# Block-wise turning of the attention output on DVE, a once-projected value bias and a residual summed by PE, in a two-layer cross-attention kernel

## The chip, the cores and the metric

The kernel runs on one core of a Trainium2 chip, all in fp32. The metric is the device time of one execution in microseconds (us). Engines: PE (TensorE), DVE (VectorE), ACT (ScalarE), POOL (GpSimd) and SP (SyncE, which here only issues DMAs). Every engine runs its own list of instructions in order and waits on semaphores.

## The reference, cut to what matters

Sixteen sequences of 128 tokens, width 128, go through two layers. H is 16 heads of width 8.

```python
# layer 0
t  = layer_norm(x, g1, be1)                       # queries, keys and values from t
p  = softmax(q @ k.T / sqrt(8) + mask)            # per head, 128 x 128
x2 = x + (p @ v) @ Wo.T + bo + (ctx @ Wg.T + bg)  # v = t @ Wv.T + bv
x3 = x2 + relu(layer_norm(x2) @ W1.T + b1) @ W2.T + b2
# layer 1
p  = softmax(q @ k.T / sqrt(8))                   # q from x3, k and v from ctx
y  = layer_norm(x3 + (p @ v) @ Wo1.T + bo1)       # v = ctx @ Wv1.T + bv1
```

## The kernel before, in words

**Batches and groups.** There are 32 batches n (16 sequences of layer 0, then 16 of layer 1) and 16 groups G of two batches, G = n // 2. Groups 0 to 7 are layer 0. The order of work is written out by hand: every engine has a function `early_step(n)` for n up to 20 and `late_step(n)` for n from 21 (`LATE`) to 31 (`LAST`), and then a tail. In a step, m = n // 2. Below, "odd step" and "even step" mean n odd or even.

**One batch.** Four units r of four heads each. `scores(n)` (PE, L234) writes four PSUM banks S; `scores_max(n, r)` (DVE, L740 or L742) takes the row maxima and copies to `t_sb`; `subtract(n, r)` (POOL, L928) subtracts them; `turn(n, r)` (PE, L273) transposes four 128x128 blocks, units 0, 2 and 3 into the single bank E, unit 1 into S0; `exps(n, r)` (ACT, L556) takes the exponential into `p_sb`. Units 2 and 3 are turned one step later. `values(n)` (PE, L251) multiplies with the values and with a column of ones, so that bank O holds the sums and the denominators with heads on partitions. Since three units share E, `turn(n, 0)` waits until `exps(n-1, 3)` has read E, and that waits for its place in ACT's list.

**The attention output.** `o_out` (ACT, L562) copies bank O to `oT`, `o_turn` (PE, L279) transposes it (two transposes), `normalise` (DVE, L751 and L753) divides by the denominators, `o_back` (PE, L284) transposes back, `a_out` (ACT, L569) copies to `aT` and adds the bias of V. After both batches of a group, `attn_out(G)` (PE, L421 and L422, in layer 1 L424) projects; `sum_x2` (DVE, L785) adds the residual; statistics, `rstd_of_b` (POOL), `norm_shift` (DVE) and `norm_b` follow.

**Other work in an odd step:** `v_project` (PE, L358 or L361, with the transposes of x3, L365, from n = 7 on), read by `v_out` (ACT, L642 and L646); `hidden_a` and `hidden_b` (PE, L374, L383). In an even step: `turn_xn`, `ff` (PE, L391), `qk` (PE, L343, L344), `turn_xn2`. From step 21 on most of this is gone, and a step is scores, turns, values and either `qk` or `v_project`. `scores(n+1)` waits until all four maxima of batch n are taken.

Of the kernel before, what the change touches and what calls it, by code (L numbers as in the profile page):

```python
# [13 lines left out]
EPS = 1e-5  # L14
# [8 lines left out]

NT, OW, VW = NH // 2, HD + 1, 32
# [9 lines left out]
def build(nc, x, ctxT, mask, w, vecs, rows, out):  # L34
    with ExitStack() as es:
# [10 lines left out]
        s_ident, s_zero, s_ones, s_og = sem("ident_made"), sem("kbd_zeroed"), sem("v_aug_set"), sem("bias_og_made")  # L46
# [4 lines left out]
        s_oT, s_oturn, s_rden = sem("o_in_sbuf"), sem("o_turned"), sem("sums_inverted")  # L51
        s_on, s_oback, s_aT = sem("o_normalised"), sem("o_turned_back"), sem("aT_in_sbuf")
        s_mb = sem("mask_bias_made")

# [13 lines left out]
        s_sub_last, s_OP_last, s_x2_last = sem("last_unit_subtracted"), sem("last_attn_out_ready"), sem("last_x2_made")  # L68
# [9 lines left out]
        bias_og = sb("bias_og", [128, 128])  # L78
        expo = sb("expo", [128, 2])
# [20 lines left out]
        oT = sb("oT", [128, NT * VW])  # L100
        rden = sb("rden", [128, NH])
        o_n = sb("o_n", [128, NH, HD])
# [42 lines left out]
        SUM_IN_D0 = NORM_IN_D0 = NG0 + 1  # L145
        sum_bank = lambda G: S_ps[2] if G == NG - 2 else D_ps[0] if G >= SUM_IN_D0 else D_ps[1]
        norm_at = lambda G: (O_ps if G >= NG - 4 else D_ps[0])[:, TG:2 * TG] if G >= NORM_IN_D0 else D_ps[1][:, 0:TG]
# [4 lines left out]
        out_bank = lambda n: S_ps[n - (LAST - 1)] if n >= LAST - 1 else O_ps  # L152

# [61 lines left out]
        def _(pe):  # L215
# [20 lines left out]

            def values(n, halves=(0, 1)):
# [6 lines left out]
                if 0 < n < LAST - 1:  # L244
                    pe.wait_ge(s_aT, n)
# [30 lines left out]
            def o_turn(n):  # L276
                pe.wait_ge(s_oT, n + 1)
                for c in range(2):
                    last = transpose(out_bank(n)[:, half(c)], oT[:, half(c)], ident[:])  # L279
                last.then_inc(s_oturn, 1)  # L280

            def o_back(n):
                pe.wait_ge(s_on, n + 1)
                transpose(out_bank(n)[:, half(0)], o_n[:, :, :].rearrange("p h d -> p (h d)"), ident[:]).then_inc(s_oback, 1)  # L284

            def turn_xn(G):

                pe.wait_ge(s_xn, G + 1)
                if G >= 3:
                    pe.wait_ge(s_x2, G - 2)  # L290
                for b in range(2):
                    last = transpose(D_ps[1][:, half(2 + b)], xn[:, half(b)], ident[:])
                last.then_inc(s_P1, 1)

            def turn_xn2(G):
# [5 lines left out]
                if NORM_IN_D0 <= G < NG - 4:  # L301
                    pe.wait_ge(s_x2, G + 2)
                    if any_group(G + 5):
                        pe.wait_ge(s_q, G + 5)
                elif G >= NG - 4:
                    pe.wait_ge(s_aT, LAST - 1)
                    pe.wait_ge(s_y, G - NG0)
# [4 lines left out]
            def turn_last(b):  # L312

                pe.wait_ge(s_xn_last, b + 1)
                transpose((E_ps, D_ps[1])[b][:, half(0)], xn[:, half(b)], ident[:]).then_inc(s_R2_last, 1)

            def qk(G):
# [17 lines left out]
                if G - 4 >= SUM_IN_D0:  # L335
                    pe.wait_ge(s_x2, G - 3)
# [57 lines left out]

            def attn_out(G):
                bank = sum_bank(G)
                if G >= SUM_IN_D0:

                    if G < NG - 2:
                        if any_group(G + 3):  # L400
                            pe.wait_ge(s_vaug, G + 4)
                        pe.wait_ge(s_x2, G)
                        if G - 2 >= NORM_IN_D0:
                            pe.wait_ge(s_y, G - 2 - NG0 + 1)
                    else:
                        pe.wait_ge(s_max, UN * N - 1)

                elif first_layer(G - 1):
                    pe.wait_ge(s_hTa, G)
                elif G > NG0:  # L410
                    pe.wait_ge(s_y, G - NG0)
                elif G == 0:
                    pe.wait_ge(s_tT, 3)
# [5 lines left out]
                for b in range(2):  # L419
                    if first_layer(G):  # L420
                        mm(bank[:, half(b)], cT[:, (2 * G + b) * S:(2 * G + b + 1) * S], W(W_G), start=True, stop=False)  # L421
                        last = mm(bank[:, half(b)], aT[:, G % 2, b], W(W_O), start=False, stop=True)  # L422
                    else:
# [3 lines left out]
            def attn_out_last(b):  # L427

                if b == 0:
                    pe.wait_ge(s_max, UN * N)  # L430
                else:
                    pe.wait_ge(s_x2, NG - 2)
                pe.wait_ge(s_aT, N - 1 + b)
                mm((S_ps[3], D_ps[0])[b][:, half(0)], aT[:, LAST_G % 2, b], W(W_O1), start=True, stop=True).then_inc(s_OP_last, 1)
# [8 lines left out]
            def early_step(n):  # L443
# [7 lines left out]
                if odd:  # L451
                    if n > 0:
                        v_project(m)
                else:
# [4 lines left out]
                    if n == 0:  # L459
                        keep_busy(14)  # L460
                    if first_layer(m - 3):
                        ff(m - 3, 0)
                if any_batch(n - 2):
                    o_turn(n - 2)
                if any_batch(n - 1):
                    turn(n - 1, 3)
                if odd and first_layer(m - 2):
                    hidden_a(m - 2)
                elif not odd and first_layer(m - 3):
                    ff(m - 3, 1)  # L470
                if any_batch(n - 2):
                    o_back(n - 2)
# [3 lines left out]
                if odd:  # L476
                    if first_layer(m - 2):
                        hidden_b(m - 2)
                    if any_group(m - 1):
                        attn_out(m - 1)  # L480
# [10 lines left out]
            def late_step(n):  # L491
# [3 lines left out]
                if n > LATE:  # L495
                    o_back(n - 3)
# [8 lines left out]
                if odd:  # L505
# [576 lines left out]
```

## Time and profile before

| what | us |
|---|---|
| median of 3 runs (lowest, highest) | 239.07 (238.85, 240.08) |
| profiled execution, its own time | 239.35 |
| its span in the profile | 237.6 |
| PE busy | 222.9 |
| POOL busy | 181.7 |
| DVE busy | 161.2 |
| ACT busy | 154.3 |

The profiled execution is 0.28 us above the median; 1.75 us of its time lie outside the span. Starts and lengths in the rows are us from the span's start. "[0.33 <-ACT p_sb]" behind a row is idle time of the engine before it and what ended it. A layer-0 or layer-1 matrix product appears as two matmul records, a transpose as one.

### The profile page before, as it was taken

The numbers are of one execution on the slowest core, as the hardware profiler recorded it, in microseconds if no ns is written. First come the engines' busy times: TensorE is split into PE (matmuls) and PEld (weight loads), VectorE is DVE, ScalarE is ACT, GpSimd is POOL, SyncE is SP. The second block draws the span as 40 slices with busy tenths as digits, with TensorE's granted clock in tenths as the row PEclk, the third lists the DMA queues.
The fourth block names the chain that finished last, engine by engine and source line by source line (L and its number), as shares of the span: only waits on it lengthen the run. The fifth ranks groups of instructions, "written<-read, shape, count | busy, mean of one in ns | idle before, by whom it ended". The sixth has DMA issues, their size and how long they took to land.

```text
span 237.6 us, 7483 instructions
## 1 busy us (share of the span) xinstructions
PE 222.9 (94%) x2424; PEld 174.0 (73%) x2424; DVE 161.2 (68%) x1260; ACT 154.3 (65%) x349; POOL 181.7 (76%) x233
## 2 busy tenths in 40 slices
PE   7978888999999999999999999999999999999862
PEld 7765565779887797878878788787677767776741
DVE  3276777667776687656766567667778887879572
ACT  2456656678767777677674776756666767767633
POOL 3779988968888888778876578576877978688851
PEclk9999999999999999999999999999999999999995
DMA  6502910000000000000000000000000101010002
GB/s 187 201 0 65 318 40 6 26 0 4 22 3 22 4 3 23 1 24 3 0 26 0 19 6 7 22 3 23 4 22 4 47 6 44 11 36 1 25 25 66
DMA packets 7670, 8.03 MB, mean 34 GB/s; under 512 B 1616, under 2 KB 6992, under 8 KB 7632
## 3 DMA queue, kind: packets, MB, share of 16 engines
q1 hardware_dynamic: 7344, 7.28, 9.3%
q8 instruction: 20, 0.33, 0.6%
q10 hardware_dynamic: 288, 0.27, 0.3%
q14 instruction: 18, 0.15, 0.2%
HBM read 4.53 MB, written 1.05 MB: 24 GB/s over the span
## 4 chain that ended last, share of the span: by engine, by line
PE 88%; DVE 4%; ACT 2%; issue 2%; POOL 2%; POOLq 0%; ACTq 0%; DVEq 0%
PE E L273 16%; PE S L234 14%; PE O L251 13%; PE D L391 6%; PE D L273 4%; PE S L273 4%; PE D L343 3%; PE O L439 3%; PE D L383 3%; PE D L374 3%; PE O L279 3%; PE D L344 3%; PE O L284 2%; DVE t_sb L740 2%; PE D L422 2%
## 5 line engine op out<-in xcount | busy, mean ns | idle before, releaser
L928 POOL TENSOR_TENSOR t_sb<-t_sb,mx 128x512 f32<-128x512 f32 x127 | 130.1, 1042 | 30.6 <-DVE t_sb L742 16.8
L556 ACT ACTIVATE p_sb<-E 128x512 f32<-128x512 f32 x85 | 50.8, 598 | 40.9 <-PE E L273 39.6
L740 DVE CUSTOM_DVE_ANT_0 t_sb<-S,mb 128x128 f32<-128x128 f32 x256 | 57.1, 285 | 25.4 <-PE S L234 25.4
L742 DVE TENSOR_SCALAR_CACHE_REDUCE t_sb<-S 128x128 f32<-128x128 f32 x256 | 56.1, 286 | 17.2 <-PE S L234 17.2
L273 PE MATMUL E<-ident,t_sb 128*128 128x128 f32 x340 | 52.7, 278 | 2.8 <-ACT p_sb L556 2.5
L273 PEld LDWEIGHTS E<-ident,t_sb 128*128 128x128 f32 x340 | 37.4, 141 | 21.8 <-issue 14.1
L234 PE MATMUL S<-kbd,q_sb 32*128 32x512 f32 x256 | 36.5, 639 | 0.0
L251 PE MATMUL O<-p_sb,v_aug 128*32 128x128 f32 x960 | 32.4, 276 | 0.0
L251 PEld LDWEIGHTS O<-p_sb,v_aug 128*32 128x32 f32 x960 | 24.4, 109 | 4.8 <-issue 3.3
L742 DVE DVE_READ_ACCUMULATOR t_sb<-S 128x1 f32 x256 | 21.2, 83 | 0.0
L740 DVE DVE_READ_ACCUMULATOR2_ANT mx<- 128x1 f32 x256 | 21.2, 83 | 0.0
L562 ACT ACTIVATE oT<-O 128x256 f32<-128x256 f32 x30 | 11.5, 384 | 8.9 <-PE O L251 8.9
L391 PE MATMUL D<-wT,hT 128*128 128x128 f32 x128 | 16.9, 275 | 0.0
L569 ACT ACTIVATE aT<-O,vec 128x128 f32<-128x128 f32 x30 | 10.9, 364 | 7.2 <-PE O L284 7.1
L391 PEld LDWEIGHTS D<-wT,hT 128*128 128x128 f32 x128 | 15.6, 192 | 0.0
L651 ACT ACTIVATE hT<-D,vec 128x256 f32<-128x256 f32 x32 | 13.7, 489 | 2.2 <-PE D L374 2.2
L234 PEld LDWEIGHTS S<-kbd,q_sb 32*128 32x128 f32 x256 | 10.0, 182 | 5.9 <-issue 5.4
L273 PE MATMUL D<-ident,t_sb 128*128 128x128 f32 x88 | 13.3, 274 | 0.0
L556 ACT ACTIVATE p_sb<-D 128x512 f32<-128x512 f32 x22 | 13.1, 596 | 0.0
L556 ACT ACTIVATE p_sb<-S 128x512 f32<-128x512 f32 x21 | 12.7, 604 | 0.0
L273 PE MATMUL S<-ident,t_sb 128*128 128x128 f32 x84 | 12.6, 273 | 0.0
L279 PE MATMUL O<-ident,oT 128*128 128x128 f32 x60 | 11.7, 276 | 0.8 <-ACT oT L562 0.8
(127 smaller groups left out, 366.0 us busy)
## 6 DMA issues: line engine op xcount, KB each, us to landing
kbd<-k_sb SPq DMA_DIRECT2D x60, 32.0 KB, 1.8
x_all<-in_x SPq DMA_DIRECT2D x8, 128.0 KB, 4.3
m_all<-in_mask SPq DMA_DIRECT2D x8, 128.0 KB, 4.4
cT<-in_ctxT SPq DMA_DIRECT2D x2, 512.0 KB, 5.5
out_dram<-y_out SPq DMA_DIRECT2D x7, 128.0 KB, 1.9
wT<-in_w SPq DMA_DIRECT2D x1, 640.0 KB, 5.6
rep<-in_rows ACTq DMA_DIRECT2D x1, 256.0 KB, 4.0
wT<-in_w SPq DMA_DIRECT2D x1, 256.0 KB, 3.0
```

Of the source, the lines that this page charges most:

```text
L234: mm(S_ps[r][:].rearrange("p (h k) -> p h k", h=UH), q_sb[tile, par, half(b)], kbd[tile, par, :, half(b)], start=True, stop=True).then_inc ...
L251: last = mm(out_bank(n)[VW * j:VW * (j + 1), half(xx)], pair[:, VW * y:VW * (y + 1)], p_sb[:, (UN * n + r) % RP, half(i)], start=(y == 0), ...
L273: last = transpose(turn_bank(n, r)[:, half(i)], t_sb[:, u % RT, i], ident[:])
L279: last = transpose(out_bank(n)[:, half(c)], oT[:, half(c)], ident[:])
L391: last = mm(D_ps[0][:, half(b)], hT[:, j, half(b)], W(W_2 + j), start=(j == 0), stop=(j == NJ - 1))
L556: A(p_sb[:, u % RP], turn_bank(n, r)[:], ACT.Exp).then_inc(s_exp, 1)
L562: A(oT[:], out_bank(n)[:, 0:NT * VW], ACT.Copy).then_inc(s_oT, 1)
L569: A(aT[:, G % 2, b], out_bank(n)[:, half(0)], ACT.Identity, bias=col(BV if first_layer(G) else BV1)).then_inc(s_aT, 1)
L651: last = A(hT[:, j0 + j], D_ps[bank][:, j * TG:(j + 1) * TG], ACT.Relu, bias=col(B1 + j0 + j))
L740: last = V.tensor_tensor_reduce(t, s, mb[:, n % 2], 1.0, -3.4e38, ALU.add, ALU.max, top)
L742: last = V.tensor_scalar(t, s, 1.0, None, ALU.mult, ALU.max, accum_out=top)
L928: G_.tensor_tensor(t, t, mx[:, u % RT].unsqueeze(2).to_broadcast([128, UH, S]), ALU.subtract).then_inc(s_sub, 1)
```

## The change

- **DVE turns in blocks.** `normalise` now reads bank O itself: a DVE transpose of 32x32 blocks (128x256, `o_t<-O`), the reciprocal, the product (its inputs `o_t` and `rden` now both lie in SBUF) and a second block transpose (128x128) that writes `aT`. `o_out`, `o_turn`, `o_back` and `a_out` are gone: 96 transposes of PE and 64 copies of ACT. The rows of Wo and Wo1 are laid out anew on the host.
- **Bias of V.** `project_bv` (PE, at n = 0 and n = 4) projects it once through Wo and Wo1, and DVE adds the result to the row biases (`add_bias`).
- **Places.** In early steps `normalise(n-2)` stands ahead of the maxima of batch n, on DVE. `attn_out(m-1)` moves from the end of an odd step to the place behind `turn(n-1, 2)`, and `v_project` moves behind `turn(n-1, 3)`. The sum of the residual and its statistics move from the next even step into the same odd step. The projections' bank is now the upper half of O, so `values` waits for `sum_x2`. In late steps `attn_out(m-2)` stands behind `values(n-2)`.
- **Last groups.** For groups 13, 14 and 15 PE adds the residual with a product with the identity, and statistics read PSUM; ACT instead of POOL normalises group 13.

```diff
             def normalise(n):
-                dve.wait_ge(s_oturn, n + 1)
-                if n > 0:
-                    dve.wait_ge(s_oback, n)
-                nv = out_bank(n)[:, 0:NT * VW].rearrange("p (t w) -> p t w", w=VW)[:, :, 0:2 * OW].rearrange("p t (y e) -> p t y e", e=OW)
+                G, b = divmod(n, 2)
+                dve.wait_ge(s_V, n + 1)
+                if late(n + 2) and b == 1 and LATE_SUM <= G - 1:
+
+                    dve.wait_ge(s_OP, G)
+                V.transpose(o_t[:].rearrange("p (q x e) -> p q x e", q=4, x=2),
+                            out_bank(n)[:, 0:NT * VW].rearrange("p (x q e) -> p q x e", x=2, q=4)).then_inc(s_oT, 1)
+                dve.wait_ge(s_oT, n + 1)
+                ov = o_t[:].rearrange("p (t w) -> p t w", w=VW)[:, :, 0:2 * OW].rearrange("p t (y e) -> p t y e", e=OW)
                 rv = rden[:].rearrange("p (t y) -> p t y", y=2)
-                V.reciprocal(rv, nv[:, :, :, HD]).then_inc(s_rden, 1)
+                V.reciprocal(rv, ov[:, :, :, HD]).then_inc(s_rden, 1)
                 dve.wait_ge(s_rden, n + 1)
...
+                dve.wait_ge(s_on, n + 1)
+                if G >= 2:
+                    dve.wait_ge(s_OP, G - 1)
+                V.transpose(aT[:, G % 2, b], o_n[:]).then_inc(s_aT, 1)
...
+            def project_bv(k):
+
+                pe.wait_ge((s_w_0, s_w_1)[k], 16)
+                pe.wait_ge(s_bv, k + 1)
+                if k == 1:
+                    pe.wait_ge(s_oT, 3)
+                mm(O_ps[:, half(2)], bv_wide[:, k], W((W_O, W_O1)[k]), start=True, stop=True).then_inc(s_bo, 1)
...
+            def residual_last(b):
+
+                if b == 0:
+                    pe.wait_ge(s_sub_last, 1)
+                else:
+                    pe.wait_ge(s_exp, UN * N)
+                mm(last_sum(b), ident[:], x3b_all[:, LAST_G - NG0, half(b)], start=True, stop=False)
...
@@ PE, tail
-            o_turn(LAST - 1)
-            attn_out(NG - 3)
-            o_back(LAST - 2)
+            attn_out(NG - 2)
             values(LAST, (0,))
-            o_back(LAST - 1)
+            residual_last(0)
             values(LAST, (1,))
-            attn_out(NG - 2)
+            residual_last(1)
             attn_out_last(0)
-            o_turn(LAST)
             turn_xn2(NG - 4)
-            o_back(LAST)
             attn_out_last(1)
...
@@ DVE, early_step
-                if not odd and any_group(m - 2):
-                    sum_x2(m - 2)
-                    stats_of_x2(m - 2)
...
+                if any_batch(n - 2):
+                    normalise(n - 2)
                 if any_batch(n):
                     scores_max(n, 0)
...
+                if odd and any_group(m - 1):
+                    sum_x2(m - 1)
+                    stats_of_x2(m - 1)
```

PE, behind the scores of an odd step (n = 19), in the kernel before. L273 is a unit's four transposes, L361 `v_project`, L365 the transposes of x3, L374 `hidden_a`; `attn_out` stands at the step's end:

```order
L273 MATMUL E<-ident,t_sb 128x128 x4
L361 MATMUL D<-wT,cT 128x128 x2
L365 MATMUL D<-ident,x 128x128 x2
L279 MATMUL O<-ident,oT 128x128 x2
L273 MATMUL E<-ident,t_sb 128x128 x4
L374 MATMUL D<-t2T,wT 128x256 x2
L284 MATMUL O<-ident,o_n 128x128
```

The same place after the change (for n up to 17 four products, L424 and L425, stand where L430 stands here). L291 is a unit's transposes, L369 and L373 `v_project` and the transposes of x3:

```order
L291 MATMUL E<-ident,t_sb 128x128 x4
L430 MATMUL O<-wT,aT 128x128 x2
L291 MATMUL E<-ident,t_sb 128x128 x4
L369 MATMUL D<-wT,cT 128x128 x2
L373 MATMUL D<-ident,x 128x128 x2
L382 MATMUL D<-t2T,wT 128x256 x2
L291 MATMUL E<-ident,t_sb 128x128 x4
L291 MATMUL S<-ident,t_sb 128x128 x4
```

`v_project` has moved from before the second E turn to behind it, and the attention output has come ahead of it.

ACT at the same place, before:

```order
L556 ACTIVATE p_sb<-E 128x512
L642 ACTIVATE v_aug<-D 128x32x8
L646 ACTIVATE x3T_all<-D 128x256
L556 ACTIVATE p_sb<-E 128x512
L651 ACTIVATE hT<-D,vec 128x256 x2
L569 ACTIVATE aT<-O,vec 128x128
```

and after:

```order
L631 ACTIVATE v_aug<-D 128x32x8
L635 ACTIVATE x3T_all<-D 128x256
L557 ACTIVATE p_sb<-E 128x512
L640 ACTIVATE hT<-D,vec 128x256 x2
L557 ACTIVATE p_sb<-E 128x512
L557 ACTIVATE p_sb<-S 128x512
```

ACT still reads `v_project`'s result (L631, L635) ahead of the second exponential from E; only `o_out` and `a_out` have left.

DVE, the attention output of one batch, before and after:

```order
L751 RECIPROCAL rden<-O 128x16
L753 TENSOR_TENSOR o_n<-O,rden 128x128
```

```order
L729 STREAM_TRANSPOSE o_t<-O 128x256
L734 RECIPROCAL rden<-o_t 128x16
L736 TENSOR_TENSOR o_n<-o_t,rden 128x128
L741 STREAM_TRANSPOSE aT<-o_n 128x128
```

The two instructions have become four that wait for each other; they stand ahead of the batch's sixteen maxima in early steps and behind them in late steps.

## Rows read from the trace of the kernel before

**Rows 1.** The page, busy time, share of the span and instructions by engine.

```profile
PE 222.9 (94%) x2424; PEld 174.0 (73%) x2424; DVE 161.2 (68%) x1260; ACT 154.3 (65%) x349; POOL 181.7 (76%) x233
```

**Rows 2.** Chain that ended last, share of the span by line.

```profile
by line: PE E L273 16.3%; PE S L234 14.0%; PE O L251 12.8%; PE D L391 6.0%; PE D L273 4.1%; PE S L273 3.9%; PE D L343 3.2%; PE O L439 3.2%; PE D L383 2.9%; PE D L374 2.9%; PE O L279 2.7%; PE D L344 2.7%; PE O L284 2.3%; issue 1.9%; DVE t_sb
```

**Rows 3.** Windows: us, busy by engine (instructions), granted clock, DMA share, GB/s.

```profile
100.00:120.00 20.00, 20.00 (x230) 16.28 (x227) 12.19 (x97) 14.11 (x33) 16.56 (x22) 1.00 0.03 10
```

**Rows 4.** Groups by line and shape: busy us, mean ns, idle before.

```profile
L928 POOL TENSOR_TENSOR t_sb<-t_sb,mx 128x512 f32<-128x512 f32 x127 | 130.1, 1042 | 30.6 <-DVE t_sb L742 16.8 <-DVE mx L740 11.4
...
L753 DVE TENSOR_TENSOR o_n<-O,rden 128x128 f32<-128x128 f32 x30 | 8.7, 291 | 1.0
...
L751 DVE RECIPROCAL rden<-O 128x16 f32<-128x16 f32 x30 | 7.6, 253 | 0.1
...
L785 DVE TENSOR_TENSOR x<-D,x_all 128x256 f32<-128x256 f32 x8 | 3.4, 425 | 11.2 <-PE D L422 11.2
```

**Rows 5.** Timeline of odd step 15: start us, length us, engine, line.

```profile
119.31 1.12 PE L234 MATMUL S<-kbd,q_sb 32*128 32x512 f32 x5
...
120.86 0.61 PE L361 MATMUL D<-wT,cT 128*128 128x128 f32 x4
...
121.06 0.60 ACT L556 ACTIVATE p_sb<-E 128x512 f32<-128x512 f32 x1 [1.24 <-PE E L273]
...
121.72 0.40 ACT L642 ACTIVATE v_aug<-D 128x256 f32<-128x256 f32 x1
...
121.80 0.63 PE L273 MATMUL E<-ident,t_sb 128*128 128x128 f32 x4
...
122.01 0.37 ACT L646 ACTIVATE x3T_all<-D 128x256 f32<-128x256 f32 x1
...
122.46 0.60 ACT L556 ACTIVATE p_sb<-E 128x512 f32<-128x512 f32 x1
...
123.24 0.60 PE L273 MATMUL E<-ident,t_sb 128*128 128x128 f32 x4
...
124.98 0.38 PE L421 MATMUL D<-wT,cT 128*128 128x128 f32 x2
...
125.96 1.08 PE L251 MATMUL O<-p_sb,v_aug 128*32 128x128 f32 x32
```

**Rows 6.** Timeline of even step 16, the same columns.

```profile
126.97 1.14 PE L234 MATMUL S<-kbd,q_sb 32*128 32x512 f32 x8
...
128.13 0.29 DVE L742 TENSOR_SCALAR_CACHE_REDUCE t_sb<-S 128x128 f32<-128x128 f32 x1 [0.83 <-PE S L234]
...
129.14 2.13 POOL L928 TENSOR_TENSOR t_sb<-t_sb,mx 128x512 f32<-128x512 f32 x2 [0.67 <-DVE t_sb L742]
...
131.52 0.60 PE L273 MATMUL S<-ident,t_sb 128*128 128x128 f32 x4
```

**Rows 7.** Timeline of the first steps, PE: step 1's turns of batch 0.

```profile
19.99 0.63 PE L273 MATMUL E<-ident,t_sb 128*128 128x128 f32 x4 [0.33 <-ACT p_sb L556]
21.40 0.63 PE L273 MATMUL E<-ident,t_sb 128*128 128x128 f32 x4 [0.78 <-ACT p_sb L556]
```

**Rows 8.** Timeline of late steps: start of step 21, and step 29.

```profile
162.64 1.14 PE L234 MATMUL S<-kbd,q_sb 32*128 32x512 f32 x8
...
206.44 1.14 PE L234 MATMUL S<-kbd,q_sb 32*128 32x512 f32 x8
...
207.60 0.29 DVE L742 TENSOR_SCALAR_CACHE_REDUCE t_sb<-S 128x128 f32<-128x128 f32 x1 [0.66 <-PE S L234]
...
210.98 0.25 DVE L751 RECIPROCAL rden<-O 128x16 f32<-128x16 f32 x1
```

**Rows 9.** Timeline of the end: last scores, last projection, last DVE instruction.

```profile
217.32 1.14 PE L234 MATMUL S<-kbd,q_sb 32*128 32x512 f32 x8
...
230.25 0.46 PE L434 MATMUL D<-wT,aT 128*128 128x128 f32 x2 [0.55 <-ACT aT L569]
...
234.19 0.55 DVE L832 TENSOR_SCALAR y_out<-O,vec 128x256 f32<-128x256 f32 x1 [1.00 <-PE O L309]
```

More of the change, by code:

```diff
@@ L274, in turn @@
                 last.then_inc(s_turn, 1)
[L276 to L284, printed above, removed]
             def turn_xn(G):
                 pe.wait_ge(s_xn, G + 1)
-                if G >= 3:
-                    pe.wait_ge(s_x2, G - 2)
+                if G >= 4:
+                    pe.wait_ge(s_hTa, G - 3)
                 for b in range(2):
@@ L422, in attn_out @@
                         last = mm(bank[:, half(b)], aT[:, G % 2, b], W(W_O), start=False, stop=True)
+                    elif G >= NG - 3:
+                        mm(bank[:, half(b)], ident[:], x3b_all[:, G - NG0, half(b)], start=True, stop=False)
+                        last = mm(bank[:, half(b)], aT[:, G % 2, b], W(W_O1), start=False, stop=True)
                     else:
@@ L451, in early_step @@
                 if odd:
-                    if n > 0:
-                        v_project(m)
+                    if any_group(m - 1):
+                        attn_out(m - 1)
                 else:
@@ L505, in late_step @@
                 if odd:
+                    if LATE_SUM <= m - 2:
+                        attn_out(m - 2)
                     if NORM_IN_D0 <= m - 4:
@@ L510, in late_step @@
                     qk(m + 1)
-                o_turn(n - 2)
                 turn(n, 0)
                 turn(n, 1)
-                if odd and SUM_IN_D0 <= m - 2 and n < LAST:
-                    attn_out(m - 2)
             for n in STEPS:
@@ L846, in k0_out, with spread_bv, add_bias @@
                                     ).then_inc(s_k0_dve, 1)
+            def spread_bv(k):
+                V.tensor_scalar(bv_wide[:, k], ident[:], 0.0, col((BV, BV1)[k]), ALU.mult, ALU.add).then_inc(s_bv, 1)
+            def add_bias(done, new, projected, row):
+                if projected:
+                    dve.wait_ge(s_bo, 1 if done == 1 else 2)
+                    V.tensor_tensor(new, O_ps[:, half(2)], row, ALU.add).then_inc(s_bsum, 1)
+                else:
+                    dve.wait_ge(s_bsum, done - 1)
+                    V.tensor_tensor(new, new, row, ALU.add).then_inc(s_bsum, 1)
             stats_of_x(0)
@@ L991, in early_step @@
                 m, odd = divmod(n, 2)
-                if odd and first_layer(m + 2) and m + 2 > 1:
-                    rstd_of_a(m + 2)
-                if not odd and any_group(m - 2):
-                    rstd_of_b(m - 2)
                 if any_batch(n):
@@ L998, in early_step @@
                     subtract(n, 1)
-                if not odd and first_layer(m - 2):
-                    biased_x2(m - 2)
+                if not odd and first_layer(m + 2) and m >= 0:
+                    rstd_of_a(m + 2)
+                if odd and any_group(m - 1):
+                    rstd_of_b(m - 1)
                 if any_batch(n):
```

254 lines of the change are left out of this document (113 added, 141 removed).

## The prediction

> **What bounds the kernel now.** I read the busy times first: PE is busy for 222.9 of 237.6 us, POOL for 181.7, DVE for 161.2 [rows 1]. The windows say that this is an average over stages: from 100 to 120 us PE is busy all the time, at a granted clock of 1.00, the upper of its two levels, 2.4 GHz [rows 3]. Then the chain that ended last, by line: it is PE nearly throughout, and the transposes that the change takes away hold 2.7% (L279) and 2.3% (L284) of it, 5.0% of 237.6 or 11.9 us [rows 2]. That is the most that their removal can give; it is given only where PE's next instruction is not waiting for something else. So the question is what comes second in each stage. The timeline of two steps shows two candidates close behind PE. In the odd step the second exponential out of bank E runs from 122.46 to 123.06, and PE's turn of the next batch into E starts at 123.24 [rows 5]: the bank is free 0.18 us before PE wants it. In the even step POOL's first two subtractions end at 131.27 and the turn that needs the second starts at 131.52 [rows 6].
>
> **What `normalise` costs now.** Four instructions in series on DVE. No row shows a block transpose. I take the row of the same shape and memories: 0.42 for 128x256 out of PSUM and 0.29 for 128x128 (L785 and L753) [rows 4], with 0.25 for the reciprocal and 0.29 for the product. Some 0.04 between dependent instructions, and the next instruction starting 0.08 ahead of the last one's end, make about 1.3 us per batch instead of 0.5. Bounds: 1.05 if the two turns come nearer to the 0.29 and 0.25 of the smaller rows [rows 4], 1.7 if each block goes through twice (0.27 and 0.13 more, at the 0.13 us that 128 further columns add from L753 to L785).
>
> The Trainium skill, "VectorE: DVE Perf Modes", section "The three transpose paths", has 311 ns for a 128x128 bf16 turn on this engine. With 0.02 more per turn, as an estimate, the forecast would rise by about 1 us.
>
> **Start, step 0.** `project_bv` is two matmul records, and PE goes straight from its filler transposes to it and on to the turns: +0.2. The second one, at n = 4, falls into a wait.
>
> **Odd steps 1 to 19: the exponential behind `v_out`.** Freed: 0.39 (two transposes, one, and the gaps at them). Moved forward: the attention output, 0.98 at the end of the step (124.98 to 125.96) [rows 5]. The four projections take the place ahead of the E turn, which anyway may not start before 121.80, 2.49 after the scores' start, since the exponential of the unit before it ends at 121.66 [rows 5]. So that turn stays at 2.49. But `v_project` now stands behind it, at 2.95. ACT starts `v_out` 0.86 after `v_project` starts (121.72 against 120.86), and the copy of x3 0.29 later [rows 5]. The exponential from E stands behind both in ACT's unchanged order. It starts at 2.95 + 0.86 + 0.29 + 0.27 = 4.37 instead of 3.15, ends at 4.97, and with 0.14 the turn into E starts at 5.11 instead of 3.93: +1.18. What the end of the step lost is 0.98 less 0.1 for the change of form that stays, 0.88. Net +0.30 a step. Six steps (7 to 17) make +1.8. In step 19 the attention output is half as long, so only half of it was there to be moved: +0.75. Without the copy of x3 (steps 3 and 5) the same working gives -0.15 each. In step 1 there is no attention output; there the two E turns stand at 19.99 and 21.40, both released by an exponential [rows 7], and `v_out`, once between them for nothing, delays the second one: +0.75. Sum of the odd steps: +3.0.
>
> **Even steps 2 to 20: the maxima behind `normalise`.** The values of the batch before last end as the scores begin. DVE idles until 1.16 after the scores' start (128.13 against 126.97) [rows 6]; `normalise` fills this idle time from 0.12 to 1.42, so the maxima start 0.26 late. POOL's two subtractions (2.13) then end at 131.53, and the turn at 131.61 instead of 131.52 [rows 6], although PE, freed of 0.33, could be there at 131.2. Steps 14, 16, 18 and 20: +0.09 each, +0.35. In steps 6 to 12 two more transposes stood ahead of that turn, so there is slack: -0.3 together. In steps 2 and 4 PE already waits for POOL, and the whole 0.26 is paid: +0.55. Sum: +0.6. The 64 copies that leave ACT are worth nothing here, because ACT waits for PE.
>
> **Late steps, 21 to 30.** 54.7 us for ten steps now (162.64 to 217.32) [rows 8, 9], 5.47 each. PE gives back about 0.4 in each, so PE alone would take 5.05. DVE: the sixteen maxima take 3.38 (207.60 to 210.98) [rows 8], `normalise` 1.3, and from step 24 on the sum (0.42), the statistics and the shift of one group per two steps, 0.66 a step. Together 5.34. From step 25 on DVE is the slower one, since scores wait for maxima. 5.1, 5.0, 5.1, 5.0 and 5.15, then five at 5.34 or a little over make 52.1: -2.6.
>
> **The tail.** The last projection starts 12.93 after the last scores (230.25 against 217.32) [rows 9]. Afterwards both late values run behind one another without two turns and two copies between them. The last turn into bank D at about 7.0, group 14 0.9, the values and residuals 1.2, with the semaphores and the last matmul's fill V is complete at 9.7; `normalise` 1.3 gives a projection at 11.2, 1.7 earlier. Of this 0.6 is lost again: DVE then has two shifts and ten statistics instructions ahead of POOL's last power. The end at DVE (234.19 now) comes 1.05 earlier. PE's twelve added records of the residual are in this count.
>
> **Sum:** 0.2 + 3.0 + 0.6 - 2.6 - 1.05 = +0.15 on the profiled execution's 239.35, that is 239.5. That execution lies 0.28 above the median, so 239.2; because the price of `normalise` can err upwards more than downwards (about 28 steps and the tail pay for each 0.1 above 1.3, and only some ten gain from each 0.1 below), I name **239.6 us**. Its own range is 237.6 to 242.
>
> **Rivals.**
> *The shared port.* The product in `normalise` has both inputs in SBUF; in the kernel before one came from bank O, so no row shows what such an instruction does beside a POOL subtraction of 1.04 us [rows 4]. If it has to wait until POOL's running instruction is over, then in late steps it is ready 0.1 after the fourth subtraction has begun and waits 0.93: DVE needs 6.27 per step, +7.5 against the forecast. In early steps POOL's tail reaches over the step's start in about ten steps, 0.3 to 0.55 each, +5. The end is 251 to 252; if only part of the instruction is waited for, 243 to 247. It decides from a wait of about 0.1 per step on. For it: POOL is busy 16.56 of 20 us [rows 3]. Against it: nothing in the trace. Chance 0.25.
> The Trainium skill, "SBUF — State Buffer", section "Who interferes with whom", says that a DVE instruction with two SBUF inputs contends with a GpSimd instruction that reads SBUF, and that the later one waits for the whole of the other. No run here shows it yet.
>
> *Dear turns.* At 1.7 for `normalise`, 0.4 more: ten even steps and nine odd ones (`attn_out` waits for `aT` from 1.55 on) 0.4 each, late steps 0.4 from step 22 on, 11 in all: 250. Half of it, 245. Chance 0.12. This and the rival before are the slower ones.
>
> *Cheap turns, or a shorter queue on ACT.* At 1.05 late steps are bound by PE again (-1.9) and the even steps' loss is gone (-1.0): 236.5. If in addition the E turn waited for nothing in odd steps, they would give 0.3 instead of taking 0.3, and 232 would be possible. Chance 0.23, nearly all of it on the first half.
>
> *The change does what it is named for:* 11.9 us less, 227. That needs every wait above to be wrong; 0.01.
>
> **How the numbers follow.** The forecast has the rest, about 0.39. A measurement can tell about 0.5%, 1.2 us, from no change. Of the forecast's case about a fifth lies below 237.9, half between, the rest above 240.3. Faster: 0.23 + 0.01 + 0.08 = 0.32. Within 0.5%: 0.20. Slower: 0.25 + 0.12 + 0.11 = 0.48. The range must reach into the cheap case and most of both dear ones: 235.0 to 250.0.
>
> **What would show it.** Right, if in odd steps the E turn waits about 0.7 for ACT, with `v_out` directly ahead of the exponential; if in even steps POOL's first subtraction starts 2.4 after the scores instead of 2.17; if late steps take 5.3 with DVE without idle time; if the last projection starts 11.2 after the last scores. The product's length or the gap ahead of it, apart by whether POOL runs, decides on the port; the length of the two block transposes decides on the price. It is wrong if `normalise` takes more than 1.4 us or less than 1.2 in total, or if ACT's exponential in odd steps starts before 4.2.

## The result, and the profile after

The changed kernel takes 246.73 us (median of 4 runs, 246.56 to 247.98) against 239.0 before in the same session: ratio 1.0325, 95% interval 1.0279 to 1.037, slower by 7.7 us. The forecast was 239.6 in a range of 235.0 to 250.0. The time is in the range, but only because the range was drawn to cover the rivals too: the case that the sum was made for (chance 0.39, nothing dearer than reckoned) did not come, and the rival of the shared port (chance 0.25) did.

The profiled execution took 246.56 us, its span is 244.8. Its busy times, and the chain that ended last, by engine (to be held against [rows 1, 2]):

```profile
PE 220.1 (90%) x2344; PEld 162.7 (66%) x2344; DVE 191.1 (78%) x1327; ACT 136.7 (56%) x287; POOL 178.6 (73%) x230
...
PE 57%; DVE 22%; POOL 8%; ACT 6%; issue 5%; DMA 1%; POOLq 0%; DVEq 0%; ACTq 0%
```

PE lost 80 records and only 2.8 us of busy time; DVE gained 30 us and now holds 22% of the chain, where before PE alone held 88%. The granted clock is nine tenths or more of full speed in every slice of both pages but the last, so it explains nothing here.

To see where the 7.2 us between the spans lie, I take the starts of the 32 `scores` from the timelines and sum the steps by stage. The last column is the run with the reciprocals in PSUM, told below; it is set here because it shows the same terms without one disturbance. Steps and sums are rounded each by itself.

| stage | before, us | after, us | difference | forecast | reciprocals in PSUM |
|---|---|---|---|---|---|
| up to the first scores | 10.72 | 10.01 | -0.71 | 0 | -0.53 |
| step 0 | 6.77 | 6.98 | +0.21 | +0.2 | +0.21 |
| odd steps 1 to 19 | 73.74 | 78.63 | +4.89 | +3.0 | +3.77 |
| even steps 2 to 20 | 71.41 | 73.59 | +2.18 | +0.6 | +0.52 |
| late steps 21 to 30 | 54.68 | 55.43 | +0.75 | -2.6 | -2.91 |
| from the last scores on | 20.24 | 20.13 | -0.11 | -1.05 | -0.70 |
| span | 237.56 | 244.76 | +7.20 | +0.15 | +0.36 |

The first line is not the change's doing (last section). Four instructions of `normalise` and POOL's subtraction, groups by line and shape (to be held against [rows 4]):

```profile
L930 POOL TENSOR_TENSOR t_sb<-t_sb,mx 128x512 f32<-128x512 f32 x127 | 129.5, 1041 | 43.0 <-DVE mx L718 22.2 <-DVE t_sb L720 19.5
...
L736 DVE TENSOR_TENSOR o_n<-o_t,rden 128x128 f32<-128x128 f32 x32 | 17.4, 544 | 1.1
...
L729 DVE STREAM_TRANSPOSE o_t<-O 128x256 f32<-128x256 f32 x30 | 13.5, 449 | 33.1 <-PE O L269 33.1
...
L741 DVE STREAM_TRANSPOSE aT<-o_n 128x128 f32<-128x128 f32 x32 | 10.0, 311 | 1.1
...
L734 DVE RECIPROCAL rden<-o_t 128x16 f32<-128x16 f32 x32 | 8.1, 253 | 1.1
```

The turns cost 0.45 and 0.31 us, near the 0.42 and 0.29 that I had taken. The product does not: 0.54 us on the mean instead of 0.29, 8.1 us more over 32 batches. The view of one tile shows that this is no steady price:

```profile
L736 DVE TENSOR_TENSOR o_n<-o_t,rden x32: 291/418/1041, 24.5 to 236.2; 128x128 f32<-128x128 f32 x32
```

Shortest, middle and longest are 0.29, 0.42 and 1.04. The timeline of an early step (n = 9) shows what the length goes with. Columns: start, length, engine, line.

```profile
77.34 0.72 POOL L965 TENSOR_TENSOR x2b<-x,rep 128x256 f32<-128x256 f32 x1
77.37 0.25 DVE L734 RECIPROCAL rden<-o_t 128x16 f32<-128x16 f32 x1
77.66 0.55 DVE L736 TENSOR_TENSOR o_n<-o_t,rden 128x128 f32<-128x128 f32 x1
```

And that of two late steps, POOL's rows ("x4" is four instructions in one row) and DVE's:

```profile
194.32 4.08 POOL L930 TENSOR_TENSOR t_sb<-t_sb,mx 128x512 f32<-128x512 f32 x4
199.32 4.04 POOL L930 TENSOR_TENSOR t_sb<-t_sb,mx 128x512 f32<-128x512 f32 x4 [0.92 <-DVE t_sb L720]
```

```profile
197.22 0.29 DVE L736 TENSOR_TENSOR o_n<-o_t,rden 128x128 f32<-128x128 f32 x1
...
202.46 1.04 DVE L736 TENSOR_TENSOR o_n<-o_t,rden 128x128 f32<-128x128 f32 x1
```

POOL's instruction ends at 78.06, the product at 78.21. POOL's fourth subtraction runs from about 202.3 to 203.36, the product that came 0.15 us behind its start ends at 203.50. In the step before, the product started at 197.22, a little ahead of POOL's fourth subtraction (the last quarter of the row from 194.32 to 198.40); it takes 0.29, and the four subtractions take 4.08 instead of 4.04. So whichever is first runs on, and the product, if second, ends about 0.15 us behind POOL's instruction.

The odd step 15, to be held against [rows 5]:

```profile
124.39 1.14 PE L240 MATMUL S<-kbd,q_sb 32*128 32x512 f32 x8
...
125.30 0.29 DVE L736 TENSOR_TENSOR o_n<-o_t,rden 128x128 f32<-128x128 f32 x1
...
127.42 0.61 PE L369 MATMUL D<-wT,cT 128*128 128x128 f32 x4
...
128.29 0.41 ACT L631 ACTIVATE v_aug<-D 128x256 f32<-128x256 f32 x1 [1.54 <-PE D L373]
...
128.58 0.37 ACT L635 ACTIVATE x3T_all<-D 128x256 f32<-128x256 f32 x1
128.84 0.60 ACT L557 ACTIVATE p_sb<-E 128x512 f32<-128x512 f32 x1
...
129.59 0.63 PE L291 MATMUL E<-ident,t_sb 128*128 128x128 f32 x4 [0.47 <-ACT p_sb L557]
```

Here no product waits, and the forecast's chain stands as worked out: `v_project` 3.03 after the scores (2.95 in the forecast), the exponential behind `v_out` at 4.45 (4.37), the turn into E at 5.20 (5.11), waiting for ACT. The step takes 8.07 against 7.68, +0.39 where I had +0.30.

### The profile page after: what moved, and what is told of

Same layout as the page of the kernel before. It is cut to its first block, busy times and chain, and to the rows that moved or that the text cites. A ratio compares the mean times of both kernels' runs of the same rounds, so it can differ in the third digit from the quotient of the medians.

```text
span 244.8 us, 7308 instructions
## 1 busy us (share of the span) xinstructions
PE 220.1 (90%) x2344; PEld 162.7 (66%) x2344; DVE 191.1 (78%) x1327; ACT 136.7 (56%) x287; POOL 178.6 (73%) x230
## 3 DMA queue, kind: packets, MB, share of 16 engines
HBM read 4.53 MB, written 1.05 MB: 23 GB/s over the span
## 4 chain that ended last, share of the span: by engine, by line
PE 57%; DVE 22%; POOL 8%; ACT 6%; issue 5%; DMA 1%; POOLq 0%; DVEq 0%; ACTq 0%
PE E L291 12%; PE O L269 9%; PE S L240 8%; POOL t_sb L930 7%; DVE t_sb L720 7%; PE S L291 4%; DVE o_n L736 3%; ACT p_sb L557 3%; PE D L391 3%; PE D L351 2%; DVE t_sb L718 2%; DVE o_t L729 2%; PE D L399 2%; PE D L291 2%; PE O L424 2%
## 5 line engine op out<-in xcount | busy, mean ns | idle before, releaser
L291 PEld LDWEIGHTS E<-ident,t_sb 128*128 128x128 f32 x340 | 36.7, 141 | 41.0 <-POOL t_sb L930 25.7
L291 PE MATMUL E<-ident,t_sb 128*128 128x128 f32 x340 | 53.9, 281 | 10.6 <-ACT p_sb L557 9.3
L720 DVE TENSOR_SCALAR_CACHE_REDUCE t_sb<-S 128x128 f32<-128x128 f32 x256 | 55.3, 286 | 2.1 <-PE S L240 2.1
L718 DVE CUSTOM_DVE_ANT_0 t_sb<-S,mb 128x128 f32<-128x128 f32 x256 | 56.0, 284 | 0.7 <-PE S L240 0.7
L729 DVE STREAM_TRANSPOSE o_t<-O 128x256 f32<-128x256 f32 x30 | 13.5, 449 | 33.1 <-PE O L269 33.1
L631 ACT ACTIVATE v_aug<-D 128x256 f32<-128x256 f32 x16 | 6.5, 403 | 24.1 <-PE D L373 11.4
L736 DVE TENSOR_TENSOR o_n<-o_t,rden 128x128 f32<-128x128 f32 x32 | 17.4, 544 | 1.1
L291 PE MATMUL D<-ident,t_sb 128*128 128x128 f32 x88 | 13.6, 277 | 1.8 <-POOL t_sb L930 1.7
L291 PE MATMUL S<-ident,t_sb 128*128 128x128 f32 x84 | 13.2, 279 | 1.2 <-POOL t_sb L930 1.0
```

The lines of the kernel that those rows point to most:

```text
L291: last = transpose(turn_bank(n, r)[:, half(i)], t_sb[:, u % RT, i], ident[:])
L718: last = V.tensor_tensor_reduce(t, s, mb[:, n % 2], 1.0, -3.4e38, ALU.add, ALU.max, top)
L720: last = V.tensor_scalar(t, s, 1.0, None, ALU.mult, ALU.max, accum_out=top)
L729: V.transpose(o_t[:].rearrange("p (q x e) -> p q x e", q=4, x=2), out_bank(n)[:, 0:NT * VW].rearrange("p (x q e) -> p q x e", x=2, q=4)).t ...
L736: V.tensor_tensor(o_n[:].rearrange("p (t y d) -> p t y d", y=2, d=HD), ov[:, :, :, 0:HD], rv.unsqueeze(3).to_broadcast([128, NT, 2, HD]), ...
```

## The experiments

Two causes were to be told apart: the product that waits for POOL, and the exponential that waits behind `v_out` in odd early steps. All runs are of the changed kernel unless said otherwise. "Before" is 238.8 to 239.0 in every comparison.

**The exponential ahead of `v_out`.** ACT, odd early steps:

```diff
                 if any_batch(n - 1):
                     exps(n - 1, 2)
-                if odd:
-                    v_out(m)
-                elif first_layer(m + 1):
+                if not odd and first_layer(m + 1):
                     xn_out(m + 1)
                 if any_batch(n - 1):
                     exps(n - 1, 3)
+                if odd:
+                    v_out(m)
```

> The changed kernel (246.7), with one thing moved: in the odd early steps ACT copies V out of PSUM (v_out) behind the exponential of the fourth unit instead of ahead of it. Theory (two causes: the exponential that waits behind v_out in odd steps, and the product that waits for POOL): the odd steps lose the 0.4 to 0.5 us that E's turn waits for ACT there, ten steps, so 3 to 4.5 us less: 242.2 to 243.7, and the even and the late steps stay. Rival (DVE alone is late, in odd steps too, by its longer normalise): the next wait in line is DVE's and takes the place of ACT's, 0 to 1 us less: 245.7 to 246.7.

Measured: 241.68 us (241.51 to 242.16), 5.0 us less than the changed kernel. Step 15 of this run:

```profile
124.01 0.60 ACT L557 ACTIVATE p_sb<-E 128x512 f32<-128x512 f32 x1 [0.87 <-PE E L291]
124.68 0.40 ACT L631 ACTIVATE v_aug<-D 128x256 f32<-128x256 f32 x1
124.97 0.37 ACT L635 ACTIVATE x3T_all<-D 128x256 f32<-128x256 f32 x1
```

The exponential starts 3.23 after the scores (at 120.78), PE's turn no longer waits, and the steps 13, 15 and 17 go from 8.07 to 7.41. That is the theory, but its figure was too small (I had said 242.2 at the least): PE then runs through, and 7.41 is even below the 7.68 of before. The odd steps give 6.2 us, and the even ones take 1.1 back, where I had said that they stay. Step 16 grows from 7.22 to 7.72, and its rows say why:

```profile
129.01 0.73 POOL L959 TENSOR_TENSOR x_all<-x_all,bias_og 128x256 f32<-128x256 f32 x1
129.10 0.79 DVE L736 TENSOR_TENSOR o_n<-o_t,rden 128x128 f32<-128x128 f32 x1
```

The shorter odd step moved the product onto an addition of POOL that it had just missed: in the changed kernel this addition ran from 132.62 to 133.35, and the product started at 133.36.

**The reciprocals in PSUM.** They go into columns of bank O that the first turn has just read; `values` of the next batch then waits for the product (`s_on`) instead of for the turn, and so does the second `project_bv`.

```diff
-                rv = rden[:].rearrange("p (t y) -> p t y", y=2)
+                rv = out_bank(n)[:, 0:NH].rearrange("p (t y) -> p t y", y=2)
```

> The changed kernel (246.7), with one thing moved: the reciprocals of the sums are written into sixteen columns of the PSUM bank O that the first turn has just read, so that the product o_n reads one operand from SBUF and one from PSUM instead of two from SBUF. Theory (the product waits for POOL's running instruction because both its operands come from SBUF): the product takes 0.29 us in every step, where it took 0.54 on the mean and 1.04 in the late steps; DVE is 8 us less busy; of these 4 to 6.5 us lie on the path, in the even early and the late steps: 240.2 to 242.7. Rival 1 (the product waits for POOL by its SBUF output or its first operand too, whatever the second one is): the product still takes 0.3 to 1.04, and the time is 246 to 247. Rival 2 (the product is short, but DVE is not late where it was long): 245 to 246.5.

Measured: 240.03 us (239.58 to 241.09, 10 runs), ratio to before 1.0048, interval 1.0028 to 1.0069. The same tile as above:

```profile
L735 DVE TENSOR_TENSOR o_n<-o_t,O x30: 286/286/289, 24.7 to 224.9; 128x128 f32<-128x128 f32 x30
L735 DVE TENSOR_TENSOR o_n<-o_t,S x2: 286/287/288, 226.2 to 229.4; 128x128 f32<-128x128 f32 x2
```

Nothing else was changed in this product: it still reads `o_t` from SBUF and writes `o_n` to SBUF. With one operand in PSUM it never waits. 6.7 of the 7.7 us are gone; by the stages of the two profiles (table above) it is 1.1 in odd steps, 1.7 in even, 3.7 in late ones and 0.6 in the tail. Both rivals fall; the time is just below the 240.2 to 242.7 that I had expected.

**Both edits.**

> The changed kernel (246.7), with the exponential of the fourth unit ahead of v_out in odd early steps and the reciprocals in PSUM, both. Theory (two causes in different steps): the gains add up to within 1 us, 7 to 11 us less: 235.7 to 239.7. Rival (both edits shorten the same wait): the time of the better one alone, 240 to 243.

Measured: 233.9 us (233.38 to 234.16), ratio to before 0.9774, interval 0.9745 to 0.9804. The two gains, 5.0 and 6.7, add to 11.8; together they give 12.8, more than the 7 to 11 that I had expected. They have different causes, and each gives more beside the other: with the product short, the shorter odd step costs the even step nothing (7.23 in steps 12 to 18).

**`v_project` back in its old place on PE**, ahead of `attn_out` and the fourth unit's turn; ACT's order as in the changed kernel:

```diff
                 if odd:
+                    if n > 0:
+                        v_project(m)
                     if any_group(m - 1):
                         attn_out(m - 1)
...
                 if odd and n > 0:
-                    v_project(m)
                     if first_layer(m - 2):
                         hidden_a(m - 2)
```

> The changed kernel (246.7), with PE's v_project in the odd early steps put back to the place that it had before the change: ahead of the fourth unit's turn (and of attn_out), so that ACT's v_out need not wait for it; v_out stays ahead of the exponential. Theory (the odd steps are long because v_out waited for v_project, and the exponential behind it): v_out starts as soon as the third exponential ends, E's turn waits for ACT no more or hardly, the uncontended odd steps go from 8.07 to about 7.7, all odd ones together 3 to 4.5 us less: 242.2 to 243.7. Rival (what is late is v_out's own 0.4 us ahead of the exponential, wherever v_project stands): 0 to 1 us less, 245.7 to 246.7.

Measured: 240.23 us (239.62 to 241.13), 6.5 less. The odd steps from 13 to 17 take 7.37. So `v_out` ahead of the exponential costs nothing as long as its input is there in time; what the change got wrong is the place of `v_project`, and either edit mends it. The gain was again larger than I had said (6.5 for at most 4.5).

**All three edits.**

> The kernel of the reciprocals in PSUM and the exponential ahead of v_out (233.9), with PE's v_project put back ahead of the fourth unit's turn as well. Theory (with v_out behind the exponential, nothing waits for v_project): no gain; the turn of the fourth unit comes 0.5 us or so later on PE, but PE has other work there, 233.5 to 234.5. Rival (hidden_b waits for v_out, and v_out for v_project): 1 to 2 us less, 232 to 233.

Measured: 232.75 us (232.68 to 233.55), ratio to before 0.974, interval 0.9719 to 0.976: the fastest kernel of the study, 6.1 us below before. From the first to the last scores it takes 201.31 against 201.98, and half of this gain is in step 19 alone (7.01 against 7.35). The rest of the 1.15 between the two medians does not stand in the steps. The time is the rival's, but its cause (`hidden_b` waiting for `v_out`) is not what the trace shows: in step 19 of the kernel of two edits PE does not idle ahead of `hidden_b`. Its one wait is ahead of the fourth unit's turn, which needs the third exponential to have read bank E:

```profile
148.29 0.71 PE L429 MATMUL O<-wT,aT 128*128 128x128 f32 x4
149.19 0.63 PE L290 MATMUL E<-ident,t_sb 128*128 128x128 f32 x4 [0.19 <-ACT p_sb L556]
```

With `v_project` ahead of it again PE has work until the bank is free, and the wait is gone.

**What an operand in SBUF costs, measured by itself.** In the kernel *before* a second product is made ahead of the first, into a tile that nobody reads; first with one operand in PSUM (`nv`), then with both in SBUF (`ident`):

```diff
+                V.tensor_tensor(spare[:].rearrange("p (t y d) -> p t y d", y=2, d=HD), nv[:, :, :, 0:HD],
+                                rv.unsqueeze(3).to_broadcast([128, NT, 2, HD]), ALU.mult)
```

> The kernel before (238.9), with its product of outputs and reciprocals made a second time by DVE into a tile that nobody reads; one operand is in PSUM and one in SBUF, as in the product itself. The twin to the next kernel. Theory (such a product never waits for POOL): the twin takes 0.29 us in every batch, DVE is 9.3 us busier, and the time grows where DVE is late, by 0.29 us in the ten late steps and little in the others: 241 to 243.5. Rival (any more DVE work next to POOL's waits for it): part of the twins take up to 1.04 us.

> The kernel before (238.9), with the same second product, but both of its operands in SBUF (the identity matrix in place of the outputs). Theory (a product of two SBUF operands waits until POOL's running instruction has ended): the twin takes between 0.29 and 1.04 us, 0.5 to 0.6 on the mean, so DVE is 16 to 19 us busier than before, and the time is 2 to 6 us above that of the kernel with the PSUM twin: 243 to 249. Rival (it was the place in the step, not the operands): the same times as the PSUM twin within 0.5 us.

Measured: 241.36 us (240.91 to 242.07) with the PSUM operand and 252.71 (252.09 to 253.47) with both in SBUF. The tile `spare` in the first and in the second:

```profile
L754 DVE TENSOR_TENSOR spare<-O,rden x30: 291/292/293, 26.1 to 224.4; 128x128 f32<-128x128 f32 x30
```

```profile
L754 DVE TENSOR_TENSOR spare<-ident,rden x32: 291/749/1061, 25.9 to 242.8; 128x128 f32<-128x128 f32 x32
```

One instruction of 0.29 us per batch, in the same place: +2.5 us on the kernel where it never waits, +13.9 where it waits for POOL. It is DVE's 22.5 us against 9.4. Its rows in step 10 (POOL, then DVE):

```profile
91.00 2.12 POOL L931 TENSOR_TENSOR t_sb<-t_sb,mx 128x512 f32<-128x512 f32 x2 [0.67 <-DVE mx L741]
```

```profile
92.22 1.05 DVE L754 TENSOR_TENSOR spare<-ident,rden 128x128 f32<-128x128 f32 x1
```

It ends 0.15 behind POOL's second subtraction, and the maxima of two more units stand behind it. Where I was wrong: the run with both in SBUF is 3.7 us above my range of 243 to 249, and its mean of 0.70 us above my 0.5 to 0.6; and I had expected the late steps to grow in the run with the PSUM operand. They did not by 0.01 us in either. In the kernel before DVE is not on their path (39.86 us busy of 49.16 between the scores of steps 22 and 31); the price is paid in the early steps.

The Trainium skill, "SBUF — State Buffer", section "Who interferes with whom", says that a DVE instruction with two SBUF inputs contends with a GpSimd instruction that reads SBUF, that one with at most one SBUF input does not, and that the order of issue decides who is blocked. By that rule the traces agree: 0.29 to 1.09 us with two inputs, 0.29 in all 64 products with one, and on POOL's side, where DVE was first, 1.09 us for a subtraction instead of 1.04 in the late steps, and up to 1.19 where both started within 0.01 us (at 37.45 in the run with the exponential moved).

**What a microsecond of DVE costs, by stage.** The turn back is done twice, once in the changed kernel and once in the kernel of all three edits:

```diff
+                V.transpose(spare[:], o_n[:])
                 V.transpose(aT[:, G % 2, b], o_n[:]).then_inc(s_aT, 1)
```

> The changed kernel (246.7), with the turn back of the normalised output done twice on DVE (once into a tile that nobody reads), 0.31 us more of DVE in each of the 32 batches. It prices DVE's time by stage. Theory (DVE on the path in the even early steps and in all late steps, ACT and PE in the odd early ones): about 20 of 32 steps grow by 0.31, so 5 to 7 us more: 251.7 to 253.7, and the odd early steps stay within 0.1. Rival 1 (DVE on the path in all steps): 32 times 0.31, 256.6. Rival 2 (the product's waits for POOL swallow it, since the product is moved against POOL's instructions): 0 to 3 us more, 246.7 to 249.7, unevenly over the steps.

> The kernel of all three edits (232.75), with the turn back done twice, 0.31 us more of DVE in each of the 32 batches, as in the run of the changed kernel with it, which took 7.3 us more. Theory (there the extra turn cost more than its place on DVE's path in some steps, by moving products against POOL's instructions; here nothing waits for POOL): the late steps and the even early ones grow by 0.2 to 0.3 us, the odd early ones by less, 4 to 7 us in all, 237 to 240. Rival (with the exponential moved, DVE is the bound of every step): 32 times 0.31 less the overlap of two DVE instructions, 8 to 10 us, 241 to 243.

Measured: 253.99 us (253.36 to 254.19), +7.3, and 236.65 (236.5 to 237.25), +3.9, for the same 9.95 us of DVE work (32 times 0.311): the first 0.3 above my range, the second 0.35 below it. With nothing waiting for POOL the even steps from 8 on grow by 0.17 to 0.20, the late ones from step 25 on by 0.16 to 0.33, and the odd ones from 7 to 17 by nothing: there DVE is not on the path. In the changed kernel these odd steps grow by 0.19 to 0.36 too, which I had put at 0.1 at most. The rows say why even a step without a waiting product (13, 15, 17) does. In step 15 of the changed kernel `attn_out` starts at 125.99, 1.60 after the scores and 0.05 behind the end of `aT`, and `v_project`, on which the step's chain hangs, stands behind it on PE. With the turn done twice, scores at 127.80:

```profile
129.27 0.27 DVE L743 STREAM_TRANSPOSE aT<-o_n 128x128 f32<-128x128 f32 x1
```

```profile
129.60 0.49 PE L425 MATMUL O<-wT,cT 128*128 128x128 f32 x2
```

`attn_out` comes at 1.80, again just behind `aT`, `v_project` at 3.23 instead of 3.03, PE's turn into E at 5.39 instead of 5.20, and the step is 0.20 longer. So in the changed kernel DVE's `normalise` is on the path of these odd steps as well, by way of `attn_out`; in the kernel of all three edits, where `v_project` stands ahead of `attn_out`, it is not.

**The residual added by DVE again.** The residual's part of the change, undone in the kernel of all three edits (ACT still normalises group 13): PE's products with the identity go, DVE adds in four instructions, of the kind

```diff
-                mm(last_sum(b), ident[:], x3b_all[:, LAST_G - NG0, half(b)], start=True, stop=False)
...
+                V.tensor_tensor(x2[:, LAST_G % 3, half(b)], last_sum(b), x3b_all[:, LAST_G - NG0, half(b)], ALU.add
+                                ).then_inc(s_x2_last, 1)
```

> The kernel of all three edits (232.75), with the third part of the change undone: the residual of the last three groups is added by DVE again, in four instructions, and PE's products with the identity are gone. Theory (DVE's additions of the last group and the one before stand one behind the other on the path of the tail, at 0.42 and twice 0.29 us, the group's before them lies beside PE's work): the tail from the last scores to the end is 0.6 to 1.3 us longer, 233.3 to 234.1, and the steps stay. Rival (the tail waits for the last batch's exponentials and values, and the sums lie beside them): within 0.3 us, 232.5 to 233.0.

Measured: 232.75 us (232.74 to 233.51), the same time, as the rival had it. The last projection and the last normalisation, with PE's sum and with DVE's:

```profile
223.90 0.49 PE L442 MATMUL D<-wT,aT 128*128 128x128 f32 x2 [0.68 <-DVE aT L741]
...
226.87 0.41 DVE L801 TENSOR_SCALAR xn<-S,mv_c,rstd_c 128x128 f32<-128x128 f32 x1 [0.65 <-POOL rstd_c L985]
```

```profile
223.10 0.49 PE L438 MATMUL D<-wT,aT 128*128 128x128 f32 x2 [1.35 <-DVE aT L737]
...
227.03 0.60 DVE L801 TENSOR_SCALAR xn<-x,mv_c,rstd_c 128x128 f32<-128x128 f32 x2 [0.92 <-POOL rstd_c L987]
```

After their last scores (212.21 and 212.12) the projection starts at 11.69 with PE's sum and at 10.98 with DVE's: the added products stand ahead of PE's last values and projections. DVE's additions take the 0.7 us back. Both end 19.6 after the last scores, so the residual on PE is worth nothing either way.

**The kernel before, with the exponential ahead of `v_out`.**

> The kernel before (238.8), with ACT's v_out behind the exponential of the fourth unit in the odd early steps, the edit that took 5 us from the changed kernel. Theory (before the change v_project stood ahead of the fourth turn, v_out was done in time, and PE was the bound of the odd steps too): 0 to 1 us less, 237.8 to 238.8. Rival (ACT's order cost the kernel before as well, and the change only made more of it): the odd steps from 7 to 17 go from 7.68 to 7.4, 1.5 to 3 us less, 235.8 to 237.3.

Measured: 239.22 us (238.88 to 239.71, 10 runs), ratio 1.0007, interval 0.9994 to 1.0019, and no step differs by more than 0.01 us. The edit that is worth 5.0 us in the changed kernel is worth nothing before: the chain through `v_out` came with the change.

## Why the prediction was right and wrong

**The step that failed** is the price of `normalise`, in one term: "0.29 for the product". I took it from a row whose instruction had one operand in PSUM [rows 4], and the new one has both in SBUF. It takes 0.54 on the mean and up to 1.04. The prediction named this as the rival of the shared port, at 0.25, with nothing in the trace against it; it came. By the prediction's own sign, "more than 1.4 us" for `normalise`, the price was wrong: 1.33 undisturbed and 0.25 of waiting make 1.58 on the mean. That 246.7 still lies in the range is owed to the rivals that the range was to cover, not to the sum.

With 0.29 restored by the reciprocals in PSUM the kernel takes 240.03, where I had forecast 239.6. Part of this nearness is luck. From the first scores on the table has +0.89 where the sum had +0.15: the odd steps came 0.8 dearer than forecast and the tail 0.35, the late steps 0.3 cheaper, and the earlier first scores hide another 0.53.

**The rival's own working** had the mechanism and its place right, and the size too large. It forecast 251 to 252; 246.7 came, in the band it gave to a partial wait, but the wait is not partial. In late steps it counted 0.93 of waiting in each, +7.5 in all; measured are 3.65 (55.43 against 51.78 in the run with PSUM). Of the ten products from 174.53 to 225.10 seven take 1.04 and three 0.29: after a long product DVE is late, the next step's product starts 0.10 ahead of POOL's fourth subtraction and passes. In early steps it counted 5, and 2.8 came.

**Odd steps**, +3.0: without the product's wait +3.77. Steps 7 to 17 +0.30 each forecast, +0.39 to +0.45 measured; step 1 +0.75 and +0.73; step 19 +0.75 and +0.77; steps 3 and 5 -0.15 each, and -0.04 and -0.11 measured (the working as it stands, less the 0.29 of the copy, gives about 0 and not -0.15). The chain was read rightly: `v_out` directly ahead of the exponential, E's turn waiting 0.47 for ACT (I had said about 0.7). What it left out is that `v_project` hangs on `aT` too, through `attn_out` (experiment with the turn done twice); it comes 3.03 after the scores instead of 2.95.

**Even steps**, +0.6: +0.52 without the product's wait, as the sum of errors of both signs. Steps 2 and 4 +0.2 each (I had 0.26), 14 to 18 between -0.03 and -0.02 (I had +0.09), 6 to 12 +0.19 in all (I had -0.3). POOL's first subtraction came 2.45 after the scores in step 16 (I had 2.4). In the changed kernel itself +2.18.

**Late steps**, -2.6: -2.91 without the wait, with the steps that PE bounds at 5.04 (I had 5.05) and DVE's at 5.38 and 5.55 (I had 5.34). They take turns: an odd step from 25 on carries a group's statistics and is DVE's, the even ones stay at 5.04, where I had 5.34 for all. In the changed kernel DVE hardly idles, as forecast, but with the product's waits in it, and the gain is eaten:

```profile
174.31:224.64 50.33, 47.24 (x558) 32.72 (x557) 49.34 (x346) 27.18 (x55) 39.64 (x44) 1.00 0.06 20
```

The window from the scores of step 22 to the last ones, columns as in [rows 3]: DVE 49.34 of 50.33.

**The tail**, -1.05: -0.70 without the wait, -0.11 with it. The last projection comes 12.27 after the last scores in the changed kernel and 11.68 with PSUM (I had 11.2). What I had put down to a shorter chain is not helped by PE's residual, which costs the projection 0.7 and saves DVE as much.

**Turns:** the rivals of dear and of cheap turns are both out. An undisturbed `normalise` holds DVE for 1.33 us (124.53 to the first maximum at 125.86), where I had 1.3. The 128x128 turn is the 311 ns that the Trainium skill, "VectorE: DVE Perf Modes", section "The three transpose paths", has for bf16; here it is fp32.

## What to carry to other kernels

When an instruction changes the memory that its operands come from, its old duration is no price for it: a DVE product of two SBUF operands beside a POOL that is busy three quarters of the time cost up to 3.6 times its length, and moving the small one of the two operands to PSUM took all of that away. When work is moved on one engine, follow its result to the engine that reads it, and see what stands behind that reader in order: here 0.4 us in every odd step from 7 on hung on a projection that was moved one place back. And when an edit gives less or more than its place says, look at the neighbouring steps for a collision that it has moved.

## What the runs showed of the hardware that I had not expected

**The product's wait ends with POOL's instruction, and is decided by 0.1 us.** Five traces have 96 products of two SBUF operands that start during a POOL instruction of two tensors and are lengthened. All end 0.14 to 0.15 us behind that instruction, whether they start 0.05 or 0.86 us behind its start, and not when a share of that has passed. This makes the time jump: an odd step shortened by 0.66 us lengthened the next product from 0.29 to 0.79. It holds the other way too: the 27 subtractions that start during such a product end 0.90 us behind the product's end. One place looks like an exception. POOL's instruction there reads one tile and two columns of scalars:

```profile
231.29 1.59 POOL L977 TENSOR_SCALAR xn<-x,mv_b,rstd_b 128x128 f32<-128x128 f32 x2
```

```profile
231.89 0.29 DVE L736 TENSOR_TENSOR o_n<-o_t,rden 128x128 f32<-128x128 f32 x1
```

The product is not lengthened, and the same place shows the same in three more traces (the exponential moved, `v_project` back, the turn done twice). But it comes 0.60 us behind the start of the first of the two instructions, of 0.80 us each, and would have ended 0.08 behind that one's end anyway, so a short wait could not be seen. The other way round such an instruction does wait: in the kernel before with the SBUF operands the product starts 0.07 ahead of it, and the two take 1.68 instead of 1.59:

```profile
236.42 0.29 DVE L754 TENSOR_TENSOR spare<-ident,rden 128x128 f32<-128x128 f32 x1
```

```profile
236.49 1.68 POOL L976 TENSOR_SCALAR xn<-x,mv_b,rstd_b 128x128 f32<-128x128 f32 x2
```

Whether POOL's instructions of this kind can make a product wait is open.

**The first scores start at one of two places.** In 13 profiles they start at 10.0 to 10.3 us (eight) or at 10.7 to 10.9 (five), in kernels of both kinds. PE's filler transposes from 1.52 on tell them apart: 28 of them take 6.00 us in the profile of before and 4.62 in that of after, at a recorded clock of 1.00 in both. At first one starts every 0.21 us, later every 0.11, and the step comes at 7.1 us in before and at 4.3 in after; over the 13 profiles it comes at 4.3 to 6.1 us where the scores are early and at 7.1 to 7.8 where they are late. I had no row for this, and it is up to 0.9 us of every comparison of two single executions, while most steps' own lengths repeat to 0.01 us. It is not the whole spread: the ten executions with the reciprocals in PSUM lie 1.5 us apart.
